# Four-layer hybrid network on one core: rows kept in SBUF across the layers, routing ranks ahead of the shared expert, and a new order inside the gated recurrence

**Trace summary.** How to read it: one execution, slowest core, us unless ns; L and a number is a source line. 1 busy time by engine, 2 the same in 40 slices (tenths; PEclk the granted TensorE clock), 3 DMA queues, 4 the chain that set the end, 5 groups by cost and what they waited for, 6 DMA issues and landing times. The chain is left out here.

```text
span 2951.9 us, 73013 instructions
## 1 busy us (share of the span) xinstructions
PE 2383.4 (81%) x27200; PEld 1569.1 (53%) x27200; DVE 1977.6 (67%) x4938; ACT 1591.5 (54%) x3639; POOL 1196.7 (41%) x2149
## 2 busy tenths in 40 slices
PE   8599999999999999977869332699999997668692
PEld 5344444444444444446548332577777776545582
DVE  6488888888878888853635533366666665755455
ACT  5467767777767777742513132456666663444230
POOL 3323434334333333354745235344444443227451
PEclk9789989999989999998879755799999998878896
DMA  6701111111121111126245673211111110862455
GB/s 223 225 18 38 42 30 40 35 35 39 37 54 40 36 35 35 35 76 224 104 127 150 202 270 139 76 41 40 44 45 46 39 34 27 268 235 87 142 147 194
DMA packets 216700, 277.11 MB, mean 94 GB/s; under 512 B 42024, under 2 KB 174005, under 8 KB 214432
## 3 DMA queue, kind: packets, MB, share of 16 engines
q1 hardware_dynamic: 185728, 211.53, 23.1%
q0 software_dynamic: 19872, 50.41, 4.9%
q10 hardware_dynamic: 10752, 10.50, 1.0%
HBM read 152.93 MB, written 123.31 MB: 94 GB/s over the span
## 5 line engine op out<-in xcount | busy, mean ns | idle before, releaser
L588 ACT ACTIVATE at_E<-at_S,at_mn 128x1024 f32<-128x1024 f32 (+4 forms) x704 | 591.6, 848 | 244.8 <-DVE at_mn L658 244.7
L658 DVE TENSOR_REDUCE at_mn<-at_S 128x1 f32<-128x1024 f32 (+4 forms) x704 | 612.5, 877 | 141.7 <-PE at_S L768 137.0
L808 PE MATMUL at_pcs<-at_E,at_c 128*32 128x256 f32 (+1 forms) x4864 | 453.4, 358 | 0.0
L768 PE MATMUL at_S<-at_sk,at_sq 96*128 96x512 bf16 (+3 forms) x1152 | 346.3, 366 | 47.7 <-ACT at_E L588 46.3
L540 POOL TENSOR_TENSOR at_kvo<-at_kh,at_vh 128x256 f32<-128x256 f32 x512 | 303.7, 627 | 0.1
L808 PEld LDWEIGHTS at_pcs<-at_E,at_c 128*32 128x32 f32 x4864 | 190.6, 110 | 94.9 <-issue 88.0
L1248 POOL DMA_INDIRECT expert_out<-m_ysb,m_dst x158 | 155.4, 984 | 150.2 <-issue 77.2
L808 PE MATMUL at_pcs<-at_Tt,at_c 128*32 128x128 f32 x1024 | 213.2, 291 | 0.0
L578 ACT ACTIVATE at_Tt<-at_S,at_mn 128x192 f32<-128x192 f32 x512 | 173.2, 421 | 65.2 <-DVE at_mn L648 64.7
L768 PEld LDWEIGHTS at_S<-at_sk,at_sq 96*128 96x128 bf16 x1152 | 79.1, 98 | 231.9 <-issue 99.0
L520 POOL TENSOR_TENSOR at_fi<-at_f,at_inv 128x12 f32<-128x12 f32 x128 | 26.3, 206 | 431.9 <-DVE at_inv L675 431.9
(11 more groups left out here) (373 smaller groups left out, 5593.2 us busy)
## 6 DMA issues: line engine op xcount, KB each, us to landing
m_xg<-expert_rows SPq DMA_DIRECT2D x158, 129.0 KB
m_yin<-expert_out SPq DMA_DIRECT2D x16, 1024.0 KB, 7.0
at_sq<-q_parts SPq DMA_DIRECT2D x192, 64.0 KB, 2.3
at_sk<-k_parts SPq DMA_DIRECT2D x192, 64.0 KB, 2.2
memory_rows<-rt_empty SPq DMA_DIRECT2D x8, 1032.0 KB, 16.5
gl_hx<-memory_rows SPq DMA_DIRECT2D x32, 258.0 KB, 3.8
m_wgu<-in_f_wgu SPq DMA_DIRECT2D x2, 4096.0 KB
fn_yin<-expert_out SPq DMA_DIRECT2D x8, 1024.0 KB, 7.6
```

What stands on the lines that cost most here:

```text
L588: nc.scalar.activation(E[:, at:at + w], S[v % NS_B][:, 0:w], ACT.Exp, bias=mn[:, q, s, 1 + j:2 + j], scale=-1.0, accum_out=rs[:, q, s, 1 + ...
L658: nc.vector.tensor_reduce(mn[:, q, s, 1 + j:2 + j], S[v % NS_B][:, 0:w], AX.X, ALU.min).then_inc(s_mn, 1)
L768: ins = nc.tensor.matmul(S[v % NS_B][:, c:c + cw], sq[:, u, t * P:(t + 1) * P], sk[:, u, c0 + c:c0 + c + cw], start=True, stop=True)
L808: ins = nc.tensor.matmul(pcs[j * R:(j + 1) * R, cols[0]:cols[1]].rearrange("p (b c) -> p b c", c=P), lhsT, rhs, start=(n, j) not in touche ...
```

**Timings so far.**

- median of 3 launches: 2961.63 us (2956.47 to 2966.79)
- the profiled execution: 2953.64 us, span 2951.9 us
- TensorE busy: 2383.4 us (81% of the span)
- VectorE busy: 1977.6 us (67%)
- ScalarE busy: 1591.5 us (54%)
- GpSimd busy: 1196.7 us (41%)
- DMA: 277.11 MB, mean 94 GB/s

**Task.**

```python
x = x + attn_a(layernorm(x))
x = x + ffn(layernorm(x))      # moe
x = x + attn_b(layernorm(x))
x = x + ffn(layernorm(x))      # the same weights
# ffn
shared = silu(x @ ws_gate) * (x @ ws_up) @ ws_down
topk_w, topk_idx = top_k(sigmoid(x @ gate_w.T), 2)
topk_w = topk_w / (topk_w.sum(-1) + 1e-20) * 2.5
routed = sum over the two experts e of topk_w * ((silu(x @ w_gate[e]) * (x @ w_up[e])) @ w_down[e])
# attn_b
rw, sel = top_k(softmax(x @ w_gate), 2); rw = rw / rw.sum(-1)
tx = the last 1024 rows sent to each memory, in order, zero rows where there are fewer
# for each memory, and once more for all rows with shared weights, 4 heads:
S = S * exp(log_sigmoid(gk) / 16)[..., None] + k[..., None] * v[..., None, :];  o = q . S
o = o_shared + rw-weighted rows back from the memories
o = o * rsqrt(mean(o * o) + 1e-5) * norm_w * silu(x @ w_g);  return o @ w_o
```

**Patch.** Five things are done together. (1) The 4096 rows stay in one SBUF tensor `Y` from the merge on: no phase but the last stores them and none loads them. The first mixture's weighted addition of the experts' results moves into the second routing, which adds them group by group, ahead of its statistics. (2) The blank rows of the second routing's table are written by the first mixture, one eighth at a time, in the loop that loads expert tiles. (3) In a mixture the ranks come ahead of the shared expert, whose products, gate and addition lag one group behind. (4) The 1/sqrt of the variances is computed for batches of groups (1, 3 and 4 groups in a mixture; 1, 2, 2 and 3 in the second routing, where GpSimd's power takes the place of ScalarE's square root). (5) In the recurrence the turned rows and the gate's product of group i+2 are issued at the end of group i, the turned rows ahead of the last value product, and VectorE updates the state ahead of the block sums.

```diff
                                  ).then_inc(kv_in, 16)
-            for c in range(NS // 2):
-                sp.wait_ge(s_z, 2 * c + 2)
-                sp.dma_start(rows(x_out, c * LW, 2 * G), z[:, c % 2, :, :]).then_inc(stored[c % 2], 16)
...
                     dve.wait_ge(x_in[c], 16)
-                if n >= 4 and half == 0:
-                    dve.wait_ge(stored[c % 2], c // 2 * 16)
                 dve.wait_ge(s_zmm, n + 1)
-                nc.vector.tensor_tensor(z[:, c % 2, half * G:(half + 1) * G, :].rearrange("p t d -> p (t d)"),
+                nc.vector.tensor_tensor(Y[:, n * G:(n + 1) * G, :].rearrange("p t d -> p (t d)"),
                                         p_z[n % 2][:, :], residual(n).rearrange("p t d -> p (t d)"), ALU.add
                                         ).then_inc(s_z, 1)
...
+        SETS = ((0, 1), (1, 4), (4, NS))
...
-            for n in range(NS):
-                sp.dma_start(acc[:, n * G:(n + 1) * G, :], rows(x, n * W, G)).then_inc(x_in[n], 16)
-                if n == 1:
-                    sp.dma_start(wgu[:, :, NE * D:(NE + 1) * D], w_gu[:, :, NE * D:(NE + 1) * D]).then_inc(shared_in, 16)
-                    sp.dma_start(wd[:, NE * D:(NE + 1) * D], w_down[:, NE * D:(NE + 1) * D]).then_inc(shared_in, 16)
+            sp.dma_start(wgu[:, :, NE * D:(NE + 1) * D], w_gu[:, :, NE * D:(NE + 1) * D]).then_inc(shared_in, 16)
...
                 sp.dma_start(xg[:, t % NB, :], xs[ds(at, P), :]).then_inc(got[t % NB], 16)
+                if x_out is None and t % 8 == 7 and t < 64:
+                    c = t // 8
+                    sp.wait_ge(blanked, 4)
+                    sp.dma_start(memory_rows[c * P * BLANK:(c + 1) * P * BLANK, :].rearrange("(p r) n -> p r n", p=P),
+                                 blank[:, :, :]).then_inc(cleared, 16)
             for u in range(NY):
                 sp.wait_ge(y_sent[u], (NTILE - u + NY - 1) // NY * 16)
+            if x_out is None:
...
-            def scale_of(n):
-                a, z = n * G, (n + 1) * G
+            def scale_of(k):
+                a, z = SETS[k][0] * G, SETS[k][1] * G
                 pool.wait_ge(s_var, z)
                 pool.tensor_scalar(varied[:, a:z], mv[:, a:z, 1], LN_EPS, None, ALU.add).then_inc(s_rstd, 1)
-                pool.wait_ge(s_rstd, 4 * n + 1)
-                pool.tensor_tensor(rstd[:, a:z], varied[:, a:z], half[:, :], ALU.pow).then_inc(s_rstd, 1)
-                pool.wait_ge(s_rstd, 4 * n + 2)
+                pool.wait_ge(s_rstd, 4 * k + 1)
+                pool.tensor_tensor(rstd[:, a:z], varied[:, a:z], half[:, a:z], ALU.pow).then_inc(s_rstd, 1)
+                pool.wait_ge(s_rstd, 4 * k + 2)
                 pool.tensor_tensor(shift[:, a:z], mv[:, a:z, 0], rstd[:, a:z], ALU.mult).then_inc(s_rstd, 1)
...
             for n in range(NS):
-                if n + 2 < NS:
-                    scale_of(n + 2)
+                if n == 1:
+                    scale_of(2)
                 pool.wait_ge(s_hn, (n + 1) * G)
...
+            def silu(n):
+                act.wait_ge(s_gu, n + 1)
+                if n:
+                    act.wait_ge(s_hid, n)
+                nc.scalar.activation(act_g[:, :], p_g[:, :], ACT.Silu).then_inc(s_act, 1)
...
                 if n + 1 < NS:
                     front(n + 1)
+                if n:
+                    silu(n - 1)
                 act.wait_ge(s_log, n + 1)
                 nc.scalar.activation(ex[:, :, :], p_l[:, 0:G * NE].rearrange("p (g e) -> p g e", g=G), ACT.Exp,
                                      scale=-1.0).then_inc(s_ex, 1)
-                act.wait_ge(s_gu, n + 1)
-                if n:
-                    act.wait_ge(s_hid, n)
...
             CH = 10
-            stats_of(0)
-            stats_of(1)
+
+            def hidden(n):
+                dve.wait_ge(s_act, n + 1)
+                if n:
+                    dve.wait_ge(s_dn, 2 * n)
+                nc.vector.tensor_tensor(hid[:, :], act_g[:, :], p_u[:, :], ALU.mult).then_inc(s_hid, 1)
+
+            def add_shared(n):
+                for half in range(2):
+                    dve.wait_ge(s_dn, 2 * n + half + 1)
+                    at = n * G + half * G // 2
+                    nc.vector.tensor_tensor(acc[:, at:at + G // 2, :].rearrange("p t d -> p (t d)"), p_d[half][:, :],
+                                            acc[:, at:at + G // 2, :].rearrange("p t d -> p (t d)"), ALU.add
+                                            ).then_inc(s_acc, 1)
+
+            for n in range(SETS[1][1]):
+                stats_of(n)
             for n in range(NS):
                 u = n % 2
...
-                    stats_of(n + 2)
                 t0, t1 = n * G, (n + 1) * G
+                if n:
+                    hidden(n - 1)
...
+                        stats_of(later)
+                else:
+                    add_shared(n - 1)
 
             dve.wait_ge(s_n, 1)
...
             for n in range(NS):
                 logits(n)
+                if n + 1 < NS:
+                    turn(n + 1)
+                if n:
+                    shared_down(n - 1)
+                ranks(n)
                 if n == 0:
                     pe.wait_ge(shared_in, 32)
-                shared_gu(n)
                 if n + 1 < NS:
-                    turn(n + 1)
-                ranks(n)
-                shared_down(n)
+                    shared_gu(n)
             pe.wait_ge(s_run, NS)
             pe.wait_ge(s_ex, NS)
             nc.tensor.matmul(p_l[:, 0:NE], ones_h[:, :], run[:, NS % 2, :], start=True, stop=True).then_inc(s_n, 1)
+            shared_gu(NS - 1)
             pe.wait_ge(s_spread, 7)
             pe.wait_ge(s_slot, NS)
             nc.tensor.matmul(p_c[:, 0:2 * P], ones[:, :], spread[:, :, :].rearrange("p a j -> p (a j)"), start=True,
                              stop=True).then_inc(s_cnt, 1)
...
+        SETS = ((0, 1), (1, 3), (3, 5), (5, NS))
...
         def _(sp):
+            def load(n):
+                at = first_tile(n) * P
+                if n >= NB:
+                    sp.wait_ge(s_mix, (n - NB + 1) * G * TOPK)
+                sp.dma_start(yin[:, n % NB, :, :], yb[at:at + W, :].rearrange("(t p) d -> p t d", p=P)
+                             ).then_inc(y_in[n % NB], 16)
+
+            load(0)
             sp.dma_start(gw[:, :, :], w_gate).then_inc(gate_in, 16)
+            for n in range(1, NB):
+                load(n)
             for n in range(NS):
                 t0 = first_tile(n)
-                sp.dma_start(xs_in[:, t0:t0 + G, :], rows(x, t0 * P, G)).then_inc(x_in[n], 16)
-            sp.wait_ge(made, 6)
-            for c in range(B * NM):
-                sp.dma_start(gx[c * CAP:(c + 1) * CAP, :].rearrange("(p r) n -> p r n", p=P), empty[:, :, :]
-                             ).then_inc(cleared, 16)
-            for n in range(NS):
-                t0 = first_tile(n)
+                if n + NB < NS:
+                    load(n + NB)
                 sp.wait_ge(s_hT, (n + 1) * KC)
...
-            pool.wait_ge(cleared, B * NM * 16)
...
             for n in range(NS):
+                if n in (2, 4):
+                    scale_of(n // 2 + 1)
...
             def stats_of(n):
-                u, t0 = n % 2, first_tile(n)
-                dve.wait_ge(x_in[n], 16)
+                u, t0 = n % NB, first_tile(n)
+                dve.wait_ge(y_in[u], (n // NB + 1) * 16)
+                for j in range(TOPK):
+                    if j:
+                        dve.wait_ge(s_mix, n * (G * TOPK) + G)
+                    for t in range(G):
+                        nc.vector.scalar_tensor_tensor(acc[:, t0 + t, :], yin[:, u, t, j * D:(j + 1) * D],
+                                                       tw_f[:, t0 + t, j:j + 1], acc[:, t0 + t, :], ALU.mult, ALU.add
...
+            AHEAD = ((3,), (4,), (5, 6), (7,))
+            for n in range(SETS[1][1]):
+                stats_of(n)
             for n in range(NS):
...
                 b = t0 * P // L
-                if n + 1 < NS:
-                    stats_of(n + 1)
-                    scale_of(n + 1)
...
+                for later in AHEAD[n] if n < len(AHEAD) else ():
+                    stats_of(later)
...
+                if i + 2 < NG:
+                    rows_T(i + 2)
                 keep_cross(i, 1)
                 keep_far(i, 1)
                 if more:
                     keep_v(i + 1, 1)
-                if i + 2 < NG:
-                    rows_T(i + 2)
             keep_y(NG - 1, 1)
...
                 masks_of(i, 0)
+                if i:
+                    update(i - 1, 1)
                 if more:
                     block_sums(i + 1)
-                if i:
-                    update(i - 1, 1)
...
             rows_T(1)
+            gate(1)
             for i in range(NG):
                 more = i + 1 < NG
                 scores_base(i, 0)
...
                 scores_far(i, 1)
+                if i + 2 < NG:
+                    rows_T(i + 2)
                 if more:
```

(70 more changed lines are left out.)

131 lines of the change are left out of this document (54 added, 77 removed).

**After the run.** New time over old: 0.9729, so faster.

The changed kernel takes 2877.48 us (median of 4, 2870.72 to 2888.98) beside 2959.05 us (2949.97 to 2966.79) for the kernel before in the same measurement: ratio 0.9729, 95% interval 0.9685 to 0.9774, so 2.7% or about 80 us faster. Measured once more, beside the later runs, it was 0.9740 (0.9714 to 0.9765). The forecast was 2840 us with a range of 2805 to 2880: the direction holds, and of the 121 us that were forecast some 40 did not come.

What follows compares the result with a forecast made beforehand. The prediction took three places, the seam, the mixtures' routing paced by GpSimd's sends, and the recurrence, to carry the sum, the rest staying as it is. With 12 us from smaller seams, 47 + 32 + 30 + 12 = 121 us gave about 2840 us, range 2805 to 2880.

Steps and rivals of the forecast that it cites:

- The seam: Between first mixture and second routing: 35 us of 82.5 us without a send were to remain, so 47 us go.
- the 32.9 us of waiting for the blank table: Second routing's start: GpSimd's idle time until the table is blank, 32.9 us, counted within the 82.5 us.
- 82.5 us without a send: Between first mixture and second routing: GpSimd idle 49.6 us during adding and storing, then 32.9 us for the blank table.
- The later groups ride under the sends: Second routing: only the first three groups' adding (10 us of 27) stands ahead of the first send; later groups overlap sends.
- The mixtures' routing: Both mixtures: GpSimd's sends set the pace; batches and ranks ahead remove an estimated 16 us each, 32 us for both.
- The recurrence: Recurrence phase: both new orders attack TensorE's waits of 22.2 us for the state and 12.5 us for turned rows; 30 us.
- 22 of 24 groups: Recurrence: the count of groups in which TensorE was said to wait for state and turned rows, 22.2 and 12.5 us.
- The other seams: Seams into both mixtures lose a store and load, half of 8.4 us each; merge and final part few waits: 12 us together.
- The rival, the fills holding up the tile loads for 132 us: Expert tile loads: eight fills of 16.5 us each delay the tiles, 132 us, time about 2973 us; given little chance, slower 0.02.

**Why the forecast had the direction and missed 40 us.**

The change makes the kernel 2.7% faster, and two places account for it: the seam between the first mixture and the second routing, from the last result row that is sent in the one to the first row sent in the other (87.8 to 40.4 us, minus 47.4: no store and load of the rows, and adding and fills no longer ahead of the sends), and the recurrence (664.4 to 630.3 us, minus 34.1: two new orders of its work). With the recurrence's old orders put back alone the kernel took 2910.72 us, 38 to 41 us more by its ratio, and the phase 669.7 us. The forecast was 2840 us, 121 us less than before, and some 40 us of it did not come, mainly because the new mixtures brought 1 us instead of 32 and the second routing lost 15 us that no term had; that 2877.48 us still lies in its range of 2805 to 2880 is luck.

**The seam, forecast at minus 47 us, came at minus 47.4.** Its parts by the runs: adding the experts' results ahead of the barrier again costs 21.8 us in the seam; storing and loading the rows again another 10.2 us, together 32.0; the remaining 15.4 us, to the 87.8 us of the kernel before, are read as its fills behind the loads. In its trace the first slots (the row numbers that a send needs) were ready at 1725.4 us, and the send started at 1741.07, behind the last fill:

```profile
1725.23 0.17 DVE L1794 CAST rt_slot<-rt_slot_f 128x8 uint32<-128x8 f32 x1
```

These 15.7 us fit the 15.4, but no run isolates the fills in that surrounding. What a fill costs hangs on what stands beside it. With the adding under the sends, the way to the first slots is long enough to hide the fills: put back alone in the changed kernel they cost the seam 3.2 us and gave the expert tiles 2.5 us or more. The forecast read the 32.9 us of waiting for the blank table as the fills' own, but 17 us of them were shared with the way to the first slots. Its two sizes were each some 4 us too small, and that cancelled: it counted 82.5 us without a send and left 35, where from one send's end to the next send's start 86.8 us became 39.4.

**"The later groups ride under the sends" was not free, and this stood in no term of the sum.** The second routing from its first send took 117.7 us instead of 102.6, so 15.1 us of the seam's gain came straight back. With the adding taken out of these rounds it took 112.0 us, so the adding is 5.1 to 5.7 us of the 15.1. The rest shows in GpSimd's timeline of the changed kernel, where a batch of deviations stands behind 16 sends and the next group's rows wait for it:

```profile
1714.52 1.67 POOL L1699 TENSOR_TENSOR rt_rstd<-rt_varied,rt_half 128x8 f32<-128x8 f32 x1
...
1723.83 1.35 POOL L1715 DMA_INDIRECT memory_rows<-rt_hx,rt_slot  x1 [7.03 <-ACT rt_hx L1728]
...
1749.27 2.30 POOL L1699 TENSOR_TENSOR rt_rstd<-rt_varied,rt_half 128x12 f32<-128x12 f32 x1
...
1759.23 1.09 POOL L1715 DMA_INDIRECT memory_rows<-rt_hx,rt_slot  x1 [7.02 <-ACT rt_hx L1728]
```

Two batches of 2.6 and 3.3 us, and 7.0 us of waiting behind each, make 20 us, and two waits for slots, 4.2 and 5.0 us, make 29 us. In the kernel before, whose deviations were VectorE's, GpSimd's waits for slots between its rounds were 8.6 us once and 2.3 to 2.4 us three times, 15.7 us:

```profile
1780.28 0.98 POOL L1676 DMA_INDIRECT memory_rows<-rt_hx,rt_slot  x1 [8.60 <-DVE rt_slot L1794]
...
1792.64 0.98 POOL L1676 DMA_INDIRECT memory_rows<-rt_hx,rt_slot  x1 [2.40 <-DVE rt_slot L1794]
```

That is 13.4 of the 15.1 us. With the adding taken out the wait of 4.2 us is gone and the rest stands as it was, 24.8 us. No run moved these deviations back to VectorE, so for the second routing this reading is argued from the rows and not shown.

**The mixtures' routing, forecast at minus 32 us for both, is the step that failed: it brought about 1 us.** From the start of the phase to the first result row the two took 148.6 + 143.7 = 292.3 us before and 146.9 + 144.2 = 291.1 us after. That GpSimd's sends set the pace was right. The forecast then took the idle time beyond the issue gaps, 37.2 us in the two mixtures, for what batches of deviations and ranks ahead would remove. In the kernel before it did not lie where the small chains for the deviations stood: 12.2 and 13.1 us stood ahead of the first send of each mixture, 8.6 and 3.3 us ahead of a late group. For the first mixture:

```profile
1401.59 1.23 POOL L1243 DMA_INDIRECT expert_rows<-m_hx,m_slot  x1 [12.21 <-ACT m_hx L1260]
...
1492.71 0.95 POOL L1243 DMA_INDIRECT expert_rows<-m_hx,m_slot  x1 [8.55 <-DVE m_slot L1370]
```

These chains, 2.0 us each and five of them between a mixture's sends, are busy time and come on top. Ahead of the first sends 25.3 us of idle time became 16.0; ahead of later groups 11.9 us became 39.9.

What was overlooked is that the chains also cut the sends into groups of 8. Without them 16 sends run together for 20 us, and in such a run the start of ScalarE's exp, which waits for TensorE's logits (the scores by which experts are chosen), comes 4.5 to 12.1 us late and near the end of the run (22 of 23 runs in six traces with these mixtures); the slots, and with them the next sends, follow it. GpSimd's idle time before its sends rose from 77.0 to 92.2 us where about 45 had been forecast.

The link between the runs of sends and the waits is shown by giving GpSimd more to do: with a fill of 1.0 us and a wait for it behind each group of 8 sends ScalarE's waits ahead of its exps in the first mixture fell from 23.1 to 4.3 us, GpSimd's idle time was 64.6 us, and the kernel took 2859.82 us, ratio 0.9701 (0.9673 to 0.9730) instead of 0.9729 (0.9685 to 0.9774) and 0.9740 (0.9714 to 0.9765), 8 to 12 us by the middle values, with intervals that overlap. The mixtures' stages took 280.5 us, where six traces with the changed kernel's mixtures have 284.6 to 292.1, so the gain is 4 to 12 us. Batches undone in the mixtures alone gave 282.2 us.

The rival, that the new order makes the wait, fell: with the old order and the batches kept exps came 11.4 and 11.2 us late in runs of 16 sends, and the ratio was 0.9792. But the order has waits of its own: the old one had 7 to 8 us ahead of some exps outside such runs, with pauses too. With pauses the old order gave 0.9740 and stages 10.0 us longer than the new one's, so putting the ranks ahead does bring something once the sends are broken up, about 10 us of the 32, 5.5 of them ahead of the first sends.

Even with pauses only about 12 of the forecast's 32 us came (292.3 to 280.5 us). Sends alone are 64 x 1.26 = 81 us of each mixture, and a pause puts 1.25 us between two sends instead of 0.30, so 6.7 us per mixture, at 7 places, went to what had to break the sends, beside 4.2 us for the chain of the large batch.

What holds the exp back is not known. The Trainium skill, "Perfetto Trace Analysis", section "Tensor Engine Instruction (MATMUL, LD_WEIGHTS)", says that the profiler computes the end of a TensorE instruction from its size instead of observing it. Here the recorded starts of the logits' matmuls end at 1417.8 us and the exp starts at 1429.6; between 1418 and 1430 us every DMA packet of the trace is one of the sends' own, so neither a load of instructions nor another transfer starts there. No run separates matmuls that finished late from signals that arrived late.

**The recurrence, forecast at minus 30 us, came at minus 34.1.** TensorE's waits for the state (22.2 us) and for turned rows (12.5 us) fell to 1.6 and 0.7 us in the phase, and were 23.3 and 14.4 us with the old orders. The waits were the right ones, and they could be taken at close to their face value: TensorE is busy for 494 of the 550 us in which they were read. The forecast's "22 of 24 groups" does not come from its rows, which have 20 and 19 waits; over the whole phase there are 23 and 22.

**The other seams, forecast at minus 12 us, came to about 6**: the merge that ends attention 1.7, final part 1.9, and of the 7.8 us by which the mixtures' first sends stand sooner behind the start of their phases (4.2 and 3.6) 5.5 go back with the old order, so that some 2.3 us are left for the load that went. These 7.8 us are inside the 1 us above.

**The rival, the fills holding up the tile loads for 132 us, fell** as the forecast thought: the tiles took 133.8 us instead of 129.5 (131.3 to 137.8 in nine traces), and 128.8 with the fills elsewhere.

The sum by the profiled executions: 47.4 and 34.1 us gained, 15.1 and 4.3 given back, 1.2 from the mixtures up to their first result rows, 9.4 from attention, merge, final part and the last stretch, together 72.7 us. Of the last stretch's 4.3 us no run says what they are: it took 178.3 to 183.3 us in ten traces of kernels that do not differ there.

**What to carry to other kernels.**

Before a small operation is taken out of a long series of GpSimd sends, look at which engine's wait it ends: here a chain of 2.0 us between groups of 8 sends was worth at least what it cost, and 1 us of idle work in its place won 4 to 12 us in the mixtures' stages. Look in the timeline where the idle time of the pacing engine lies before calling it removable: a page's sum does not tell the wait ahead of the first send from the waits between sends. Then follow the next slot back to the engine that makes it, and price that chain without the old pacing. Two waits that end at the same instruction have to be priced together: the fills were 15 us beside one neighbour and 3 us beside another.

**What the runs showed of the hardware.**

An indirect send of 128 rows mostly occupies GpSimd for 0.95 to 0.98 us (single ones up to 1.35 us), and in a series the next follows 0.30 us later, 1.26 to 1.28 us from start to start in every trace here. In the six traces with the changed kernel's mixtures there are 23 unbroken runs of 16 such sends, 20 us long. In 22 of them an exp that waits for TensorE came 4.5 to 12.1 us late and started between 4.5 us before and 2.9 us behind the end of the run; in the other, the end of its mixture, the last exp started 2.7 us into the run and had not waited. The kernel before has a wait of 15.3 us in the one such run of its first mixture, and none in that at the end of its second, where the last exp started with the first send. With pauses of 1.25 us after every 8 sends the longest wait was 3.2 us in the new order of work and 7.9 us in the old.

GpSimd's power operation took 1.04 us for 4 columns of 128 rows, 1.67 for 8, 2.30 for 12 and 2.94 for 16: about 0.16 us for each column and 0.4 us fixed.

A switch of ScalarE between silu and exp is a table load of 1.28 us in every round of the mixture. The Trainium skill, "ScalarE activation tables: per-element evaluation and per-set limits", section "What a function is on this engine", puts two functions of different sets 1283 ns apart; the trace agrees.

The attention, the same code in all kernels, ended between 1304.4 and 1321.8 us in eleven traces, and the mixtures' stages up to their first result rows, the same code in six, took 284.6 to 292.1 us. What moves them stays open, so that effects of a few us are not clear of it.
